# Two memsets with waits in GpSimd's queue between the indirect DMAs of each batch

## The diff under test

Each of the three stages gets a scratch tile of 128x4 numbers. After the second and after the fourth indirect DMA of a batch (of a turn in placing) GpSimd clears this tile and waits on a semaphore until that is done. In placing a count on another semaphore follows, for which nobody waits.

```diff
@@ placing: build
+        pause = s("pause", (P, 4))
...
                             pool.indirect_dma_start(
                                 xy_d, bass.IndirectOffsetOnAxis(ap=idx[:, j, c:c + 1], axis=0), rec_c[:, j, c, :], None,
                                 bounds_check=last_row, oob_is_err=False).then_inc(m.written[j], 16)
+                            if c % 2:
+                                pool.memset(pause[:, :], 0.0).then_inc(m.paused, 1)
+                                pool.wait_ge(m.paused, it * 4 + (j * 2 + c // 2 + 1))
+                                pool.sem_inc(m.turn, 1)
@@ attention: attention_edges
+        pause = s("pause", (P, 4))
...
+                pauses = 0
...
                         pool.indirect_dma_start(
                             kv[:, b % SETS, u, :], None, kv_d, bass.IndirectOffsetOnAxis(ap=slot_dst[:, b * BT + u:b * BT + u + 1], axis=0),
                             bounds_check=last_row, oob_is_err=False).then_inc(loaded[b % SETS], 16)
+                        if u % 2:
+                            pauses += 1
+                            pool.memset(pause[:, :], 0.0).then_inc(m.paused, 1)
+                            pool.wait_ge(m.paused, pauses)
```

More of the change, by code:

```diff
@@ L460, in edge_sort @@
                 "given_ready", "looked", "picked", "found_ready", "packed*2", "written*2", "kinds_ready", "kinds_step", "cleared",
-                "kinds_stored", "turn", "ln_step", "std_ready", "x_added", "xn_turned", "xnT_copied", "prod_ready", "rows_ready",
+                "kinds_stored", "turn", "paused", "ln_step", "std_ready", "x_added", "xn_turned", "xnT_copied", "prod_ready", "rows_ready",
                 "light_hot", "light_ready", "lights_done", "light_step", "shift_ready", "shifted") as (block, m):
@@ L1119, in attention_edges @@
         out_ps = pb(st, "out_ps", (P, 2, 512))
-        with phase(nc, "ae", "turn", "q_clear", "q_ready", "sel_ready", "kT_ready", "kT_copied",
+        with phase(nc, "ae", "turn", "paused", "q_clear", "q_ready", "sel_ready", "kT_ready", "kT_copied",
                    "scores_ready", "own_ready", "top_ready", "low_ready", "exp_ready", "z_ready", "rz_ready",
@@ L1884, in pooling_edges @@
         sc_ps, out_ps = pb(st, "pe_sc", (P, 2, 512)), pb(st, "pe_out", (P, 2, 512))
-        with phase(nc, "pe", "loaded", "const_ready", "turn", "src_ready", "edge_step",
+        with phase(nc, "pe", "loaded", "const_ready", "turn", "paused", "src_ready", "edge_step",
                    "sel_ready", "scores_ready", "own_ready", "part_ready", "sum_ready", "low_ready", "exp_ready", "weights_ready",
```

## The computation

```python
edge_index = jnp.stack([src, dst])
edge_index_t = jnp.stack([src, dst], axis=1)
x = x + _L0_gnn_ref(_layernorm(x, axis=-1), edge_index_t, edge_type_3, ...)
x = x + _L0_ffn_ref(_layernorm(x, axis=-1)[None], ...)[0]
x = x + _L1_gnn_ref(_layernorm(x, axis=-1), edge_index, edge_weight, ...)
x = x + _L1_ffn_ref(_layernorm(x, axis=-1)[None], ...)[0]

# in _L0_gnn_ref, three times (H = 4 heads of DH = 64):
scores = jnp.einsum('ehd,egd->ehg', Q[src], K[tgt]) / jnp.sqrt(jnp.float32(DH))
attn = jax.nn.softmax(scores, axis=-1)
msg = jnp.einsum('ehg,egd->ehd', attn, V[tgt]).reshape(-1, HID)
msg = msg + Ee[et]
proj = msg @ Wo.T + bo
return jax.ops.segment_sum(proj, src, num_segments=n_nodes)

# in _L1_gnn_ref:
score = a_s[:, src] + a_d[:, dst] + aw_e[:, None] * elem[None, :] + ab[:, None]
w = jnp.exp(-jax.nn.relu(score / 20.0))
pooled = jax.vmap(lambda wi, fi: seg(wi[:, None] * fi))(w, dst_f)
row_sum = jax.vmap(lambda wi: seg(wi))(w)
out = pooled / row_sum[:, :, None]
```

## Where the time went without the edit

| | us |
|---|---|
| time, median of 3 runs (lowest to highest) | 4802.46 (4798.76 to 4814.47) |
| profiled execution, its own time | 4811.02 |
| profiled execution, span | 4809.2 |
| TensorE matmul, busy | 3339.8 (69%) |
| VectorE, busy | 2741.7 (57%) |
| GpSimd, busy | 2522.7 (52%) |
| ScalarE, busy | 1957.7 (41%) |
| all of GpSimd's gathers in attention (L1145), busy | 1322.6 |
| all of its scatters in placing (L744), busy | 421.0 |
| all of its gathers in pooling (L1897), busy | 420.4 |

### One profiled run, no edit

The page is one execution under the profiler, slowest core; times in us unless marked ns, Lnnn a source line. Parts: engine busy times, 40 slices in busy tenths (PEclk is TensorE's granted clock), DMA queues, the critical chain, the costliest instruction groups (busy, mean ns, idle before and its releaser), DMA issues. The chain is left out here.

```text
span 4809.2 us, 103073 instructions
## 1 busy us (share of the span) xinstructions
PE 3339.8 (69%) x29864; PEld 2622.2 (55%) x29865; DVE 2741.7 (57%) x8908; ACT 1957.7 (41%) x8400; POOL 2522.7 (52%) x2373
## 2 busy tenths in 40 slices
PE   3555554578878787878787878887767445555677
PEld 3333332267767655767774567776554333333566
DVE  7666666466666645666674566666542434444523
ACT  0222221166666516666661566666223212222132
POOL 2555655556666425666651566666104566666101
PEclk9975555799999999999998999999878655555589
DMA  1111001455555414555551455555107533333000
GB/s 61 41 36 35 2 1 25 145 146 161 162 161 162 131 52 142 161 162 160 162 146 42 137 161 162 161 162 161 37 24 235 77 87 86 86 86 86 15 28 22
DMA packets 209061, 493.69 MB, mean 103 GB/s; under 512 B 73145, under 2 KB 97301, under 8 KB 207880
## 3 DMA queue, kind: packets, MB, share of 16 engines
q0 software_dynamic: 149120, 429.71, 31.8%
q1 hardware_dynamic: 59799, 62.33, 4.2%
HBM read 430.59 MB, written 62.94 MB: 103 GB/s over the span
## 5 line engine op out<-in xcount | busy, mean ns | idle before, releaser
L1145 POOL DMA_INDIRECT kv<-kv_table,slot_dst x1200 | 1322.6, 1102 | 673.6 <-PE out_ps L1296 372.7
L1296 PE MATMUL out_ps<-hid,kv 128*64 128x64 f32 x9984 | 536.8, 231 | 395.9 <-DVE hid L1245 245.7
L1296 PEld LDWEIGHTS out_ps<-hid,kv 128*64 128x64 f32 x9984 | 416.9, 137 | 529.0 <-DVE hid L1245 297.2
L1283 PE MATMUL sc_ps<-ae_q,ae_kT 128*128 128x128 f32 x4992 | 651.1, 285 | 21.7 <-ACT ae_kT L1154 20.3
L1171 ACT ACTIVATE ae_q<-qT 64x32 f32 x2496 | 568.6, 228 | 238.7 <-issue 175.6
L1214 DVE TENSOR_REDUCE ae_own<-sc_ps 128x64 f32<-128x1024 f32 x312 | 382.1, 1225 | 475.4 <-remote 417.3
L1283 PEld LDWEIGHTS sc_ps<-ae_q,ae_kT 128*128 128x128 f32 x4992 | 604.9, 198 | 53.4 <-issue 20.8
L744 POOL DMA_INDIRECT edge_records<-rec_c,idx x416 | 421.0, 1012 | 379.3 <-ACT rec_c L504 259.5
L1198 DVE TENSOR_TENSOR totals<-totals,out_ps 128x32 f32 x2496 | 447.9, 179 | 208.5 <-DVE totals L1198 1.9
L1897 POOL DMA_INDIRECT kv<-feature_table,slot_dst x412 | 420.4, 1020 | 220.4 <-DMA kv<-kv_table,slot_dst 113.0
L1172 ACT ACTIVATE ae_q<-qT 64x32 f32 x2496 | 529.0, 212 | 0.0
(11 more groups left out here) (445 smaller groups left out, 5624.9 us busy)
## 6 DMA issues: line engine op xcount, KB each, us to landing
kv<-kv_table,slot_dst POOLq DMA_INDIRECT x1248
et_w<-in_EW SPq DMA_DIRECT2D x56, 192.5 KB
expert_in<-kv SPq DMA_DIRECT2D x14, 512.0 KB
et_xs<-expert_in SPq DMA_DIRECT2D x56, 128.0 KB
expert_out<-et_o POOLq DMA_DIRECT2D x56, 128.0 KB, 3.3
edge_records<-rec_c,idx POOLq DMA_INDIRECT x416
kv<-feature_table,slot_dst POOLq DMA_INDIRECT x416
nodes_placed<-kv SPq DMA_DIRECT2D x12, 512.0 KB
```

The lines of the kernel that those rows point to most:

```text
L1145: pool.indirect_dma_start(kv[:, b % SETS, u, :], None, kv_d, bass.IndirectOffsetOnAxis(ap=slot_dst[:, b * BT + u:b * BT + u + 1], axis=0), ...
L1283: last = pe.matmul(sc_ps[:, k % 2, i, :, u * HW:(u + 1) * HW], kT[:, u, i, :], q[:, k % FEW, u, :, :, :].rearrange("p e h w -> p e (h w)") ...
L1296: last = pe.matmul(o[e * DH:(e + 1) * DH, :], kv[:, k, u, D + head * DH:D + (head + 1) * DH], wgt[:, k % 2, u, head * H:(head + 1) * H, :] ...
```

## Timing with the edit

The edit cost 3.4% of the run time.

| | before | after |
|---|---|---|
| time, median of 8 runs each (us) | 4810.21 | 4969.13 |
| lowest to highest (us) | 4798.76 to 4814.47 | 4964.18 to 4976.04 |
| ratio, 95% interval | | 1.0335 [1.0324, 1.0346] |
| span of the profiled execution | 4809.2 | 4967.1 |
| placing, first to last scatter of GpSimd | 709.3 | 702.6 |

The kernel became 159 us slower. By stage, from the starts in the two traces: placing -7, attention +145, pooling +21, which makes 159. TensorE's clock is no rival: one execution of the new kernel took 4968.96 us at a mean granted clock of 0.795, another 4973.10 us at 0.861.

What follows compares the result with a forecast made beforehand. The prediction took VectorE and TensorE to carry attention's loop, with GpSimd's idle time hiding the pauses in attention and pooling. Only placing's 6 us was added: 4802 + 6 = 4808 us, range 4750 to 4895 us.

Steps and rivals of the forecast that it cites:

- That GpSimd does not set the pace of attention and pooling: Attention and pooling: GpSimd's idle 1.17 and 1.24 us per batch exceed the added 0.8 us, so their batches stay put.
- a chance of a gain: Attention: VectorE's 1.47 us wait ends after GpSimd's fourth DMA; pauses breaking up the burst may shorten it; faster: chance 0.27.
- The price of a pause: All three stages: 0.10 us memset plus 0.30 us issue gap, an estimated 0.4 us, 0.8 us per batch.
- Placing, a loss of 6 us, at most 22: Placing: records land up to 0.8 us later; 27 ScalarE waits bound the loss at 22 us, a quarter taken, 6 us.
- The idle time that the prediction spread over 54 gaps: Placing: GpSimd's 259.5 us idle over 54 gaps, about 4.8 us per two turns, ended by ScalarE.
- The way to the other side: Attention and pooling: draining pauses of 0.75 us need 1.5 where 1.2 are idle; 125 us lost, 4930 us; slower: chance 0.30.
- The range, 4750 to 4895 us: Whole kernel: the range given around the predicted 4808 us; chance of staying within 0.3%: 0.43.

## Looking back

### Why the prediction was wrong

The main cause, outright: in attention and pooling the wait for TensorE's sums stood inside GpSimd's first gather of a batch; behind the memset's wait it became an instruction of its own, and GpSimd's gather starts 0.74 us after the signal instead of 0.26. Each batch runs in a closed loop through GpSimd: its four gathers hold back TensorE's signals, and the signal of the sums releases the next gathers. That the signals go by the gathers is to be seen in the two traces: the signal of the scores comes 5.91 us after the batch's first gather before the change and 5.86 us after it, while the last matmul of the scores is over 2.85 us ahead of that signal before and 3.3 us after. So the late answer adds 0.45 us to every batch of attention (6.50 to 6.95 us, medians). 0.45 us times 3 x 98 waiting batches is 132 of attention's 145 us; the other 13 us are not accounted for. With a second wait and no memset at all the kernel took 4970 us; with all memsets and the two waits in the other order 4828 us; with the change 4969 us and without it 4810.

Point by point:

- **That GpSimd does not set the pace of attention and pooling** (its 1.17 us of idle time per batch was taken for slack): wrong, and the step that failed. The idle time was part of a loop. In the kernel before, TensorE signals its sums 6.24 us after GpSimd's first gather of the batch, GpSimd starts the next batch's gathers 0.26 us after that, and both together are the batch of 6.50 us. A delay at that place is paid nearly in full (0.45 of 0.48 us), however long GpSimd stands idle around it. That it loads four batches ahead does not help: in attention no engine waits for the gathered rows, but the gathering holds back TensorE's signals. With two gathers per batch in place of four a batch took 4.99 us and the kernel 4339 us.
- **The hint that was there**: the last batches of a layer, for which all gathers have been issued. In the trace before:

```profile
1648.45 0.38 PE L1296 MATMUL out_ps<-hid,kv 128*64 128x64 f32 x4 [0.47 <-issue]
1648.54 1.23 DVE L1214 TENSOR_REDUCE ae_own<-sc_ps 128x64 f32<-128x1024 f32 x1 [1.38 <-remote]
...
1653.66 1.15 PE L1296 MATMUL out_ps<-hid,kv 128*64 128x64 f32 x32
1653.77 1.23 DVE L1214 TENSOR_REDUCE ae_own<-sc_ps 128x64 f32<-128x1024 f32 x1 [0.18 <-PE sc_ps L1283]
...
1658.74 1.22 DVE L1214 TENSOR_REDUCE ae_own<-sc_ps 128x64 f32<-128x1024 f32 x1
...
1663.69 1.22 DVE L1214 TENSOR_REDUCE ae_own<-sc_ps 128x64 f32<-128x1024 f32 x1
```

  Beside the gathers VectorE stands 1.38 us before its reduction and TensorE stops in the middle of its sums; without them both gaps close and a batch takes 4.95 to 4.97 us (1653.77 to 1658.74 to 1663.69). The prediction did note that VectorE's wait ends only after GpSimd's fourth gather, but used it as a chance of a gain instead of asking which engine closes the loop.
- **The price of a pause** (an estimated 0.4 us each, 0.8 us per batch): not what failed. The pause behind the second gather moves the third from 1.30 to 1.39 us after the second, 0.08 us; the one behind the fourth costs 0.48 us. That is 0.57 us in all, less than the estimate and far less than the idle 1.17 us, and 0.45 us of it came through. The pauses of attention were not equal: the first is almost free (with it alone a batch takes 6.51 us), the second is the loss.
- **Placing, a loss of 6 us, at most 22**: it took 7 us less, 702.6 us. The placing code without any pause took 709.3 us in the kernel before, and 704.3 and 700.9 us in the runs with a second wait and no memset and with gathered rows of 16 bytes, so the total shows no difference. It hides two changes that the prediction did not have. Before, GpSimd stood over 1.5 us for ScalarE's records ahead of 36 of 103 turns; after, ahead of none, as the records lie ready some 6 us (median) before the turn's first scatter. In their place GpSimd's own pauses (0.92 us of standing after the second scatter of a turn, where it was 0.30, and at least 1.01 us after the fourth) now set the pace, 6.7 us a turn. That is why ScalarE waits longer for landed records (43.8 us in 27 waits before, 553.6 us in 102 after) and the stage still does not grow. The idle time that the prediction spread over 54 gaps, 4.8 us each, was also misread: one of them, the wait ahead of the very first scatter, is 90.0 of the 259.5 us, which leaves 3.2 us each for the others.
- **The way to the other side** (a pause that drains the queue at 0.75 us, for which no row stood, 4930 us): its sign was right, its mechanism wrong. Nothing had to exceed the idle time, and with all memsets but the waits in the other order the kernel was only 0.4% slower than before (4828 us).
- **The range, 4750 to 4895 us**, rested on the idle time as slack and so ended 74 us short of 4969.

In pooling the same late answer (0.75 us after the signal, 0.26 before) adds 21 us, not 0.45 us in each of 103 batches: GpSimd now stands for the sums ahead of 57 batches, where it stood ahead of 95, and the others' gathers start without standing.

### What to carry to other kernels

Idle time before a wait is slack only if the signal that ends it does not depend on the waiting engine. Find a stretch in which that engine has nothing to do, such as the last batches of a loop, and compare the period there: 4.95 us against 6.50 us said here that GpSimd set the pace. Where an engine answers a signal inside such a loop, keep the wait for that signal in the instruction that is to start, and let other waits, long over, take the place ahead of it; the order of two lines was worth 141 us. In the three kernels here with two waits ahead of a gather, the wait that the program states first stayed in the gather, and the one stated last became the instruction of its own.

### What the runs showed of the hardware

- **A wait of its own costs 0.48 us on GpSimd ahead of an indirect DMA**: 0.26 us from the signal to the start of the DMA where the wait is part of it, 0.74 us where a separate instruction waits (medians in attention of the kernel before, of the change and of the run with a second wait and no memset; in pooling 0.26 and 0.75 us). Why it costs that is not shown. The Trainium skill, "Advanced Engine Details and Errata", section "Sequencer and Instruction Queues", says that an engine instruction is pushed into the engine's queue and waits there for its semaphores, while a control instruction starts executing in the sequencer's microcode; the trace agrees in that the separate wait appears as an instruction of the sequencer (17 ns, 294 times), and the page gives no price.
- **With four indirect DMAs of GpSimd in each batch, TensorE's signal of the scores comes late.** In attention before the change the signal of the scores comes 2.85 us (median) after the recorded end of their last matmul; in the last three batches of a layer, without gathers, 0.01 us after it. The row's length does not matter: with rows of 16 bytes in place of 2 KB the signal came 2.87 us late and the batch took 6.53 us against 6.50. With half the DMAs the batch took 4.99 us and the signal came 0.01 us after the matmul, but there the DMAs are issued before the scores end. What holds the signal was not found. The Trainium skill, "SBUF — State Buffer", section "SBUF: two separate sides", says that DMA traffic and compute engines do not contend, and that TensorE never waits on anyone at its ports. The run with short rows agrees on the traffic; no run here shows which part of an indirect DMA delays TensorE's signal.
- **A gathering indirect DMA of 128 rows keeps GpSimd for the same time at either length**: 1.30 us from one to the next with rows of 2 KB and with rows of 16 bytes.
- **One pause in placing was a gain.** With the pause behind the second scatter of each turn alone, placing took 646.0 us against 709.3, and the kernel 4755 us against 4806 for the kernel before on that chip. With both pauses it took 702.6 us. The traces show where: GpSimd stood over 1.5 us for ScalarE's records ahead of 36 of 103 turns without a pause, of 9 with one and of none with two, but the second pause makes it stand at least 1.01 us after every turn, and its own queue then sets the pace (6.7 us a turn, 5.95 us with one pause, medians). Why the records come sooner with a pause was not tried.
